# The order of two pairs of score matmuls in each beat of a cross-attention kernel

## The edit

In each beat of TensorE's program, the pair of scores for the exponentials (`scores`) is issued before the pair for the maximum (`scores_for_max`). The one matmul of `sum_findings`, which runs once, stays ahead of both. No other engine's program is touched.

```diff
             def step(t, par):
                 for s in range(BEATS):
-                    if exists(t + 1):
-                        if isinstance(t, int) and t == -1 and s == 0:
-                            sum_findings()
-                        scores_for_max(t + 1, 1 - par, s)
+                    if isinstance(t, int) and t == -1 and s == 0:
+                        sum_findings()
                     now = attended(t, par, s)
                     if now:
                         i, b, b_par = now
                         scores(b, b_par, i)
+                    if exists(t + 1):
+                        scores_for_max(t + 1, 1 - par, s)
                     tasks = list(placed(PE_WORK, t, par, s))
```

## The program it belongs to

```python
q = hidden_state @ Wq + bq
k = encoder_hidden_state @ Wk + bk
v = encoder_hidden_state @ Wv + bv
q = q.reshape(b, l, KVH, GROUPS, HD).transpose(0, 2, 3, 1, 4)
k = k.reshape(b, s, KVH, HD).transpose(0, 2, 1, 3)
v = v.reshape(b, s, KVH, HD).transpose(0, 2, 1, 3)
scores = jnp.einsum('bkgld,bksd->bkgls', q, k) * scale
scores = scores + encoder_attention_mask[:, :, None, :, :]
attn = jax.nn.softmax(scores, axis=-1)
out = jnp.einsum('bkgls,bksd->bkgld', attn, v)
out = out.transpose(0, 3, 1, 2, 4).reshape(b, l, H)
out = out @ Wo + bo
x = out + hidden_state
```

## Baseline

| what | value |
|---|---|
| time, median of 3 runs | 663.87 us (663.83 to 665.39) |
| the profiled execution's own time | 659.39 us |
| its span | 657.6 us |
| TensorE (PE) matmuls busy | 600.0 us, 91% of the span |
| TensorE weight loads (PEld) busy | 323.9 us, 49% |
| VectorE (DVE) busy | 514.4 us, 78% |
| ScalarE (ACT) busy | 422.8 us, 64% |
| GpSimd (POOL) busy | 345.2 us, 52% |
| mean granted TensorE clock | 0.957 of full speed |

### Profiler output for the unedited kernel

The page is one execution under the profiler, slowest core; times in us unless marked ns, Lnnn a source line. Parts: engine busy times, 40 slices in busy tenths (PEclk is TensorE's granted clock), DMA queues, the critical chain, the costliest instruction groups (busy, mean ns, idle before and its releaser), DMA issues.

```text
span 657.6 us, 12076 instructions
## 1 busy us (share of the span) xinstructions
PE 600.0 (91%) x3746; PEld 323.9 (49%) x3746; DVE 514.4 (78%) x691; ACT 422.8 (64%) x679; POOL 345.2 (52%) x425
## 2 busy tenths in 40 slices
PE   2448899999999999999999999999999999997973
PEld 2435364645555555555555554646455554542412
DVE  2726777888888888888888888888888878888744
ACT  4214667676767677676867677676767676765551
POOL 5314433475565656474664666464755556543343
PEclk9759899999999999999999999999999999997977
DMA  8983726356382726456462817365563827072011
GB/s 310 297 190 117 174 87 176 124 135 188 100 227 75 190 89 170 156 138 193 106 208 81 230 63 177 128 160 171 129 193 94 229 77 183 31 175 76 35 33 64
DMA packets 58177, 95.05 MB, mean 145 GB/s; under 512 B 13728, under 2 KB 36256, under 8 KB 58144
## 3 DMA queue, kind: packets, MB, share of 16 engines
q1 hardware_dynamic: 58144, 94.66, 50.5%
HBM read 64.23 MB, written 29.36 MB: 142 GB/s over the span
## 4 chain that ended last, share of the span: by engine, by line
PE 87%; DMA 4%; DVE 4%; SPq 2%; ACT 2%; issue 1%; POOL 0%; POOLq 0%; DVEq 0%
PE s_pair L495 26%; PE work_bank L473 23%; PE sum_bank L528 19%; PE work_bank L480 16%; PE turn_bank L540 3%; DMA q_stack<-q_scratch 2%; DVE tops L746 2%; DMA biases<-in_b_qkv 1%; ACT probs L645 1%; PE turn_bank L575 1%; DMA q_scratch<-q_parts 0%; DVE wq_l L826 0%; SPq L254 0%; SPq L255 0%; DVE resid L792 0%
## 5 line engine op out<-in xcount | busy, mean ns | idle before, releaser
L746 DVE TRANSPOSE_TENSOR_REDUCE tops<-s_pair 128x32 f32<-128x1024 f32 x256 | 318.7, 1245 | 100.6 <-PE s_pair L495 91.6
L645 ACT ACTIVATE probs<-s_pair 128x1024 f32<-128x1024 f32 x256 | 262.0, 1024 | 174.5 <-PE s_pair L495 171.8
L495 PE MATMUL s_pair<-q_stack,k_stack 50*128 50x512 f32 (+1 forms) x1024 | 194.3, 453 | 26.0 <-DVE tops L746 12.3
L495 PEld LDWEIGHTS s_pair<-q_stack,k_stack 50*128 50x128 f32 (+1 forms) x1024 | 78.5, 187 | 134.7 <-DVE tops L746 85.2
L528 PE MATMUL sum_bank<-probs,v_ones 128*32 128x512 f32 x1024 | 140.0, 619 | 1.1 <-ACT probs L645 1.1
L401 POOL TENSOR_TENSOR attn_l<-attn,attn_h 128x256 fp32r<-128x256 f32 x64 | 47.1, 736 | 76.7 <-ACT attn_h L675 76.7
L473 PE MATMUL work_bank<-xT_h,wq_h 128*128 128x256 f32 x256 | 78.4, 306 | 4.7 <-DVE wq_l L826 4.7
L444 POOL TENSOR_TENSOR resid<-resid,bo_row 128x1024 f32<-128x1024 f32 x16 | 38.0, 2375 | 65.7 <-DMA resid<-in_x 65.7
L473 PE MATMUL work_bank<-xT_l,wq_h 128*128 128x256 f32 x256 | 72.0, 281 | 0.0
L473 PE MATMUL work_bank<-xT_h,wq_l 128*128 128x256 f32 x256 | 71.9, 281 | 0.0
L473 PEld LDWEIGHTS work_bank<-xT_h,wq_h 128*128 128x128 f32 x256 | 49.0, 191 | 27.7 <-issue 27.4
(11 more groups left out here) (75 smaller groups left out, 774.1 us busy)
## 6 DMA issues: line engine op xcount, KB each, us to landing
q_scratch<-q_parts SPq DMA_DIRECT2D x32, 512.0 KB, 3.9
q_stack<-q_scratch SPq DMA_DIRECT2D x64, 256.0 KB, 4.9
c_full<-in_ctx_cols SPq DMA_DIRECT2D x16, 512.0 KB, 5.3
x_full<-in_x_cols SPq DMA_DIRECT2D x16, 512.0 KB, 5.9
q_stack<-q_scratch SPq DMA_DIRECT2D x64, 128.0 KB, 5.7
resid<-in_x SPq DMA_DIRECT2D x16, 512.0 KB, 4.7
out_y<-normed SPq DMA_DIRECT2D x15, 512.0 KB, 5.8
k_scratch<-k_parts SPq DMA_DIRECT2D x16, 256.0 KB, 2.1
```

Source lines behind the costliest of these rows:

```text
L495: last = nc.tensor.matmul(dst[:, h, :], k_stack[par][r, grp, st * P:(st + 1) * P], q_stack[par][r, GROUPS * grp + 2 * pair:GROUPS * grp + ...
L645: nc.scalar.activation(probs[:, 2 * (i % 4):2 * (i % 4) + 2, :], s2_pair[:, :, :], ACT.Exp).then_inc(exp_done, 1)
L746: nc.vector.tensor_reduce(tops[:, grp, st, :].rearrange("p (k n) -> p k n", k=2)[:, :, 16 * pair:16 * (pair + 1)], s1_pair[:, :, :].rearra ...
```

## Expected

The prediction took TensorE to bound the middle of the kernel. From 663.87 us it added 2.4 us for stalls at turned maxima and subtracted 1.5 us for filled waits: 664.8 us, 8 times in 10 between 661.0 and 669.0 us.

## On the chip

The edit cost 1.1% of the run time.

The kernel takes 671.6 us after the change (median of 5 runs), against 663.9 us before: 1.0112 times as long, 95% interval 1.0064 to 1.0159, that is 4 to 11 us slower. Run a second time beside other kernels it took 672.4 us, 1.0108 times (1.0055 to 1.0160). The ratio leaves out one slow run of the five (680.2 us, at a mean granted clock of 0.931), and since the first trace of the changed kernel shows that run, the rows here are of a second one.

A forecast was written before the change was run, and what follows sets the result against it.

The forecast's parts named there:

- TensorE is the bound: Middle of the kernel: TensorE itself limits; its score matmuls idled only 3.1 us from 100 to 600 us.
- VectorE's loop is neutral: VectorE's maximum: it gets its pair later, and its buffer is asked for again just as much later; no cost.
- The chain through ScalarE: Beat turning a group's maxima: maximum 0.13 us later delays the exponential, TensorE waits about 0.15 us; 16 batches, 2.4 us lost.
- The gain of 1.5 us: Score matmuls, 100 to 600 us: the new order may fill half of their 3.1 us of waits.
- The way to slower that the prediction named: Two of four turning beats per batch stall 0.3 us each: 9.6 us, no gain, 673.5 us; slower by over 0.3%: 0.33.

## Afterwards

### Why the prediction was wrong

The prediction was 664.8 us, between 661 and 669; 671.6 us was measured, 1.12% slower.

**The main cause.** The kernel takes a batch a step, in 16 beats. With the pair for the exponentials first, the pair for the maximum is finished 0.23 us later in a beat, VectorE starts on it that much later, and everything behind it in VectorE's queue moves along. In two beats of sixteen TensorE has no slack for that. In beat 1 the key projection waits for the residual add, which empties the bank that the projection writes: the beat takes 2.58 instead of 2.31 us. In beat 5 ScalarE gets the group's maxima late, and the next exponential, which stands behind their copy and the eviction of the keys, frees its buffer too late: 2.59 instead of 2.28 us. A step takes 37.09 instead of 36.55 us, and over the whole run the two beats are 6.5 us longer, of the 7.4 us by which the kernel is slower. With the old order put back in beats 0 and 6 alone a step took 36.62 us. With the old order in beat 0 alone beat 1 went back to 2.36 us and beat 5 stayed. With ScalarE's key eviction put behind the exponential beat 5 went back to 2.28 us and beat 1 stayed.

**TensorE is the bound.** Right. In seven steps in the middle of the kernel before no matmul waited for another engine. That is why 0.23 us on another engine passes straight into the time where it meets TensorE.

**"VectorE's loop is neutral": too narrow.** For the score buffer alone it was right: the buffer is asked for as much later as it is freed later. But VectorE does more than read that buffer. The residual add stands behind the maximum in its queue and frees a bank for the key projection, whose place in TensorE's program didn't move. In the kernel before, the add ended at 334.44 us (333.77 + 0.67) and the projection started at 334.49; after the change 300.46 and 300.51. The prediction followed the readers of the two score buffers and put this half of the loss at nothing: it measured 0.27 us a step, 3.2 us over the run. The Trainium skill, page "PSUM — Partial Sum Buffer", section "Engine vs sequencer instructions", says that VectorE's and ScalarE's queues are strictly first in, first out, and that matmuls start in program order. The trace agrees: after the change the residual add (299.79) came behind the group's reduction (299.48), and the exponential (310.45) behind the copy and the evictions (309.54 to 310.56).

**The chain through ScalarE: right mechanism, half its size.** The prediction let the maximum start 0.13 us later and TensorE wait 0.15 us, once in a batch. The maximum started 0.22 us later (0.95 instead of 0.73 us into the beat), the exponential ended 0.24 us later, and TensorE waited 0.29 us. The stall came in full in nine steps and not in 16; in four others beat 5 grew by only 0.1 us. So the term of 2.4 us measured 3.3 us. The 0.13 us were the difference between the starts of the two readers in that beat. But there VectorE was still busy with the statistics when its scores came, so that row hid part of the shift; and the statistics stand behind the maximum of the beat before, and moved too, from 0.19 us ahead of the beat's beginning (304.31) to 0.04 us behind it (306.92). These are rows of the kernel before:

```profile
304.12 0.65 DVE L799 BATCH_NORM_STATS2 stats<-resid 128x6 f32<-128x512 f32 x1
...
304.93 0.18 DVE L802 BATCH_NORM_AGGREGATE mean_var<-stats 128x2 f32<-128x6 f32 x1 [0.16 <-DVE stats L799]
```

and after the change:

```profile
306.96 0.65 DVE L799 BATCH_NORM_STATS2 stats<-resid 128x6 f32<-128x512 f32 x1
...
307.77 0.18 DVE L802 BATCH_NORM_AGGREGATE mean_var<-stats 128x2 f32<-128x6 f32 x1 [0.16 <-DVE stats L799]
```

Beat 0, where VectorE waited for its scores, shows the full shift, 0.23 us.

**The gain of 1.5 us: none was there.** The 3.1 us of waits between 100 and 600 us were taken for something that the full steps lose. They all stood in the drain; these are rows of the kernel before:

```profile
591.66 0.74 PE L495 MATMUL s_pair<-q_stack,k_stack 48*128 48x512 f32 x4 [1.16 <-DVE tops L746]
...
593.99 0.74 PE L495 MATMUL s_pair<-q_stack,k_stack 48*128 48x512 f32 x4 [0.57 <-DVE tops L746]
...
595.84 0.74 PE L495 MATMUL s_pair<-q_stack,k_stack 48*128 48x512 f32 x4 [1.11 <-ACT probs L645]
...
598.21 0.74 PE L495 MATMUL s_pair<-q_stack,k_stack 48*128 48x512 f32 x4 [0.30 <-DVE tops L746]
```

1.16 + 0.57 + 1.11 + 0.30 is all of the 3.1 us. After the change the same group waited 6.5 us.

**The way to slower that the prediction named** had the right size in a batch, two stalls of 0.3 us each. Over the run they make 6.5 us and not its 9.6, since not all 16 batches have both in full, so that its 673.5 us came close partly by luck. It named no other cause than the turned maxima and the exponential behind them; one of the two stalls was the wait for VectorE's residual add instead.

**What stays open.** With the old order put back in beats 0 and 6, so that both waits were gone, the kernel was still 0.2 to 1.0% slower than before, and with the new order outside the loop alone 0.2 to 0.8%. In these runs the mean granted clock was 0.948, against 0.954 in those of the kernel before. A straight line through the 46 compared runs of the kernel before gives 4.1 us for each 0.01 of the clock, with a scatter of 1.1 us. What a kernel takes beyond that line is an estimate of its cost at an equal clock: 6.2 and 7.3 us for the change in its two sets of runs, 6.7 us for the new order in the loop alone, 2.6 us for it outside the loop alone, 2.7 us with the old order in beats 0 and 6, and nothing (-0.1 us, standard error 0.2) for the new order in the drain alone.

By this estimate the order in the drain costs nothing but what goes with the clock. It had been suspected, since in the trace of the change the weights' pair waited there for the DMA of the maxima (0.86 and 1.99 us) and held the other pair behind it. But the drain took 90.4 us in the trace of a kernel with the old order in it, 90.7 us in that of one with the new order, and 86.2 us in the trace before. Why the clock was lower is not shown. A part of what the clock leaves over may be another wait: in the traces of the two kernels with the old order in beats 0 and 6 the first score matmuls of two steps near the end (at 555.23 and 592.49 us in the one trace, 553.05 and 590.34 us in the other) waited 1.8 and 1.4 us in total for the DMA of the stacked queries, and in the trace before they didn't wait. No run separates this wait, and what puts off that DMA is open.

### What to carry to other kernels

When the order of two pieces of work on the busiest engine is swapped, follow not only the two buffers they write, but each engine's whole queue behind their readers: every later task there moves too, and each release that meets the busiest engine without slack is paid in full, once in every repetition. Size such a shift in a beat where the reader was waiting for its data; where it was still busy with something else, the row hides the shift. And before waits are counted as a gain to be had, look where in the span they stand: here the full steps had none.

### What the runs showed of the hardware

The granted clock at the ends of the run differed from one execution to the next, and the time with it: the same kernel before took 656.6 us at a mean granted clock of 0.970, 663.6 us at 0.950 and 669.1 us at 0.942. In the trace of the change it stood at 0.50 (1.2 GHz) from 606 to 619 us, behind three waits of TensorE of 0.86, 0.89 and 1.99 us between beats without projections, and four score matmuls took 1.22 us there instead of 0.74. The kernel before shows it too, but shorter: 0.50 from 602 to 608 us, behind waits of 0.30 to 1.16 us. In the middle, from 207 to 467 us, where TensorE never waits over 0.3 us, it was 1.00 in every trace. So a fraction of a per cent in the whole time is read better from the length of a step than from a few runs.
